# A gated GNN layer: the reset-gated product written into the PSUM bank of the candidate's input part

**Profiler page.** One profiled execution on the slowest core, in us unless ns is written; L12 is line 12 of the kernel. 1 busy time (PEld: TensorE's weight loads), 2 busy tenths in 40 slices (PEclk: granted clock), 3 DMA queues, 4 the chain that ended last, 5 costly groups with the idle time before them and its releaser, 6 DMA issues.

```text
span 1891.1 us, 22872 instructions
## 1 busy us (share of the span) xinstructions
PE 1874.5 (99%) x8792; PEld 869.6 (46%) x8792; DVE 1141.0 (60%) x1908; ACT 694.4 (37%) x978; POOL 64.0 (3%) x43
## 2 busy tenths in 40 slices
PE   7999999999999999999999999999999999999998
PEld 4444444444444444444444444444444444444444
DVE  5656575665756566565665655657566565655654
ACT  3433333333333333433333333333333333333342
POOL 1000000000000000000000000000000000000000
PEclk9999999999999999999999999999999999999999
DMA  4213232131321413213132221323213132141210
GB/s 146 80 37 95 51 84 61 22 104 40 89 55 22 111 33 100 50 38 94 40 89 55 71 57 39 94 50 83 60 24 100 44 86 58 22 111 33 56 29 28
DMA packets 259478, 120.14 MB, mean 64 GB/s; under 512 B 208768, under 2 KB 242816, under 8 KB 259456
## 3 DMA queue, kind: packets, MB, share of 16 engines
q1 hardware_dynamic: 259456, 119.85, 24.7%
HBM read 52.70 MB, written 16.78 MB: 37 GB/s over the span
## 4 chain that ended last, share of the span: by engine, by line
PE 97%; issue 1%; DVE 1%; DMA 0%; POOL 0%; ACT 0%; SPq 0%; DVEq 0%; POOLq 0%
PE agg_ps L701 9%; PE agg_ps L699 9%; PE r_ps L675 4%; PE z_ps L677 4%; PE in_ps L677 4%; PE r_ps L677 4%; PE z_ps L676 4%; PE r_ps L676 4%; PE in_ps L676 4%; PE in_ps L675 4%; PE z_ps L675 4%; PE r_ps L667 4%; PE z_ps L667 4%; PE hn_ps L667 4%; PE z_ps L666 4%; PE hn_ps L666 4%
## 5 line engine op out<-in xcount | busy, mean ns | idle before, releaser
L482 DVE SCALAR_TENSOR_TENSOR pre_sb<-hn_ps,bhn,r_sb 128x512 f32<-128x512 f32 x192 | 144.1, 751 | 326.5 <-ACT r_sb L357 324.3
L357 ACT ACTIVATE r_sb<-r_ps,bsum,gate_unscale 128x512 f32<-128x512 f32 x192 | 148.2, 772 | 445.7 <-PE r_ps L677 445.7
L361 ACT ACTIVATE n_sb<-pre_sb,bih_sb,gate_unscale 128x512 f32<-128x512 f32 x192 | 156.1, 813 | 382.4 <-DVE pre_sb L486 382.4
L699 PE MATMUL agg_ps<-mask,nat_hi 128*128 128x512 f16 x768 | 291.1, 379 | 1.3 <-ACT prod_sb L396 1.3
L701 PE MATMUL agg_ps<-mask,nat_lo 128*128 128x512 f16 x768 | 291.1, 379 | 0.0
L501 DVE TENSOR_TENSOR dif_sb<-z_sb,dif_sb 128x512 f32<-128x512 f32 x192 | 132.9, 692 | 86.5 <-ACT z_sb L364 72.8
L364 ACT ACTIVATE z_sb<-z_ps,bsum,gate_unscale 128x512 f32<-128x512 f32 x192 | 146.9, 765 | 67.3 <-PE z_ps L677 67.3
L368 ACT ACTIVATE hT_hi<-hT 128x512 f16<-128x512 f32 x128 | 80.6, 630 | 201.3 <-DVE hT L503 201.3
L486 DVE TENSOR_TENSOR pre_sb<-in_ps,pre_sb 128x512 f32<-128x512 f32 x192 | 132.8, 692 | 24.2 <-PE in_ps L677 7.8
L665 PE MATMUL hn_ps<-hT_hi,wh_hi 128*128 128x512 f16 x384 | 145.5, 379 | 1.9 <-issue 1.9
L675 PE MATMUL r_ps<-agg_hi,wx_hi 128*128 128x512 f16 x384 | 145.5, 379 | 0.4 <-DVE agg_lo L517 0.4
(11 more groups left out here) (100 smaller groups left out, 2679.8 us busy)
## 6 DMA issues: line engine op xcount, KB each, us to landing
adj_in<-adj SPq DMA_DIRECT2D x32, 1024.0 KB, 7.3
x_in<-x SPq DMA_DIRECT2D x32, 512.0 KB, 3.9
out<-x_out SPq DMA_DIRECT2D x32, 512.0 KB, 2.9
nat_hi<-hT_hi SPq DMA_TRANSPOSE x128, 2.4
nat_lo<-hT_lo SPq DMA_TRANSPOSE x128, 2.5
w_sb<-w_t SPq DMA_DIRECT2D x3, 256.0 KB, 4.8
wih_sb<-wih_t SPq DMA_DIRECT2D x2, 384.0 KB, 4.6
whh_sb<-whh_t SPq DMA_DIRECT2D x1, 768.0 KB, 7.5
```

Of the source, the lines that this page charges most:

```text
L357: act.activation(r_sb[:, j, :], r_ps[:, :], ACT.Sigmoid, bias=bsum[:, j:j + 1], scale=gate_unscale[:, 0:1]).then_inc(r_sig, 1)
L361: act.activation(n_sb[:, j, :], pre_sb[:, j, :], ACT.Tanh, bias=bih_sb[:, 2 * DC + j:2 * DC + j + 1], scale=gate_unscale[:, 0:1]).then_inc ...
L482: dve.scalar_tensor_tensor(out=pre_sb[:, j, :], in0=hn_ps[:, :], scalar=bhn[:, j:j + 1], in1=r_sb[:, j, :], op0=ALU.add, op1=ALU.mult).the ...
L699: pe.matmul(agg_ps[j][:, :], nat_hi[m][:, j, c, :], mask[m][:, c, :], start=c == 0, stop=False)
```

**Timings so far.**

- time before, median of 3 runs: 1893.22 us (1893.15 to 1893.42)
- profiled execution, time: 1892.86 us
- profiled execution, span: 1891.1 us
- PE busy: 1874.5 us (99%), 8792 matmuls
- DVE busy: 1141.0 us (60%)
- ACT busy: 694.4 us (37%)
- DVE, `pre_sb<-hn_ps,bhn,r_sb`, 192 of them: 144.1 us, mean 751 ns
- DVE, `pre_sb<-in_ps,pre_sb`, 192 of them: 132.8 us, mean 692 ns
- granted clock of TensorE: 0.998 of full speed

**Reference program.**

```python
def _gru_cell(inp, h, w_ih, w_hh, b_ih, b_hh):
    gi = inp @ w_ih.T + b_ih
    gh = h @ w_hh.T + b_hh
    i_r, i_z, i_n = jnp.split(gi, 3, axis=-1)
    h_r, h_z, h_n = jnp.split(gh, 3, axis=-1)
    r = jax.nn.sigmoid(i_r + h_r)
    z = jax.nn.sigmoid(i_z + h_z)
    n = jnp.tanh(i_n + r * h_n)
    return (1.0 - z) * n + z * h
...
A = (adj != 0).astype(x.dtype)          # adj: (32, 512, 512), x: (32, 512, 256)
h = jnp.maximum(_layernorm(x, axis=-1), 0.0)
for i in range(3):
    m = jnp.einsum('bnd,de->bne', h, weight[i])
    aggr = jnp.einsum('bst,bsd->btd', A, m)
    h = _gru_cell(aggr, h, w_ih, w_hh, b_ih, b_hh)
return x + h
```

**Change tried.** Before, DVE makes `(hn + bhn) * r` in SBUF (`pre_sb`), waits for the incoming part in `in_ps`, adds the two into `pre_sb`, and ACT takes the tanh of `pre_sb`. After, DVE writes `(hn + bhn) * r` into the bank `in_ps` itself, TensorE accumulates the incoming part onto it, and ACT takes the tanh of `in_ps`. The addition on DVE and `pre_sb` go. TensorE waits for the product (`gated`) before it starts the incoming part of a half, and that block is moved to the end of each half; ACT takes z's sigmoid ahead of the tanh. DVE writes a product only after the tanh of the half before has read the bank. At the start four small matmuls (`cover`) write the bank once.

```diff
@@ ACT, gates(p, q, j)
-                act.wait_ge(pre_ready, halves(p, q, j))
-                act.activation(n_sb[:, j, :], pre_sb[:, j, :], ACT.Tanh, bias=bih_sb[:, 2 * DC + j:2 * DC + j + 1],
-                               scale=gate_unscale[:, 0:1]).then_inc(n_tanh, 1)
                 act.wait_ge(z_ready, halves(p, q, j))
                 act.activation(z_sb[:, j, :], z_ps[:, :], ACT.Sigmoid, bias=bsum[:, DC + j:DC + j + 1],
                                scale=gate_unscale[:, 0:1]).then_inc(z_sig, 1)
+                act.wait_ge(in_ready, halves(p, q, j))
+                act.activation(n_sb[:, j, :], in_ps[:, :], ACT.Tanh, bias=bih_sb[:, 2 * DC + j:2 * DC + j + 1],
+                               scale=gate_unscale[:, 0:1]).then_inc(n_tanh, 1)
@@ DVE
-            def pre_n(p, q, j):
+            def pre_n(p, q, j, first):
 
                 dve.wait_ge(r_sig, halves(p, q, j))
                 dve.wait_ge(hn_ready, halves(p, q, j))
-                dve.scalar_tensor_tensor(out=pre_sb[:, j, :], in0=hn_ps[:, :], scalar=bhn[:, j:j + 1],
+                if j > 0:
+                    dve.wait_ge(n_tanh, halves(p, q, j - 1))
+                elif not (first and q == 0):
+                    dve.wait_ge(n_tanh, halves(p, q - 1, DC - 1))
+                else:
+                    dve.wait_ge(in_covered, 1)
+                dve.scalar_tensor_tensor(out=in_ps[:, :], in0=hn_ps[:, :], scalar=bhn[:, j:j + 1],
                                          in1=r_sb[:, j, :], op0=ALU.add, op1=ALU.mult).then_inc(gated, 1)
-                dve.wait_ge(in_ready, halves(p, q, j))
-                dve.wait_ge(gated, halves(p, q, j))
-                dve.tensor_tensor(pre_sb[:, j, :], in_ps[:, :], pre_sb[:, j, :], ALU.add).then_inc(pre_ready, 1)
@@ PE
-            def incoming(dst, l, g, start):
+            def incoming(dst, l, g, seeded=False):
 
                 cols = slice(g * P, (g + 1) * P)
                 for d in range(DC):
-                    pe.matmul(dst[:, :], wx_hi[:, l, d, cols], agg_hi[:, d, :], start=start and d == 0, stop=False)
-                    pe.matmul(dst[:, :], wx_lo[:, l, d, cols], agg_hi[:, d, :], start=False, stop=False)
+                    pe.matmul(dst[:, :], wx_hi[:, l, d, cols], agg_hi[:, d, :], start=False, stop=False,
+                              skip_group_check=seeded)
+                    pe.matmul(dst[:, :], wx_lo[:, l, d, cols], agg_hi[:, d, :], start=False, stop=False,
+                              skip_group_check=seeded)
                     last = pe.matmul(dst[:, :], wx_hi[:, l, d, cols], agg_lo[:, d, :], start=False,
-                                     stop=d == DC - 1)
+                                     stop=d == DC - 1, skip_group_check=seeded)
                 return last
+
+            def cover():
+
+                for c in range(SC):
+                    mm = pe.matmul(in_ps[:, c * P:(c + 1) * P], ident_h[:, :], ident_h[:, :], start=c == 0, stop=True,
+                                   skip_group_check=True)
+                mm.then_inc(in_covered, 1)
@@ PE, item(p, q, first, last)
                 if before:
-                    pe.wait_ge(pre_ready, halves(p, q - 1, DC - 1))
+                    pe.wait_ge(gated, halves(p, q - 1, DC - 1))
                 hidden(hn_ps, l, m, 2 * DC, True).then_inc(hn_ready, 1)
                 hidden(r_ps, l, m, 0, False)
                 if before:
                     pe.wait_ge(z_sig, halves(p, q - 1, DC - 1))
                 hidden(z_ps, l, m, DC, False)
                 pe.wait_ge(agg_hi_ready, halves(p, q, DC - 1))
                 pe.wait_ge(agg_lo_ready, halves(p, q, DC - 1))
-                incoming(r_ps, l, 0, False).then_inc(r_ready, 1)
+                incoming(r_ps, l, 0).then_inc(r_ready, 1)
+                incoming(z_ps, l, DC).then_inc(z_ready, 1)
+                pe.wait_ge(gated, halves(p, q, 0))
                 incoming(in_ps, l, 2 * DC, True).then_inc(in_ready, 1)
-                incoming(z_ps, l, DC, False).then_inc(z_ready, 1)
 
                 pe.wait_ge(r_sig, halves(p, q, 0))
                 hidden(r_ps, l, m, 1, False)
-                incoming(r_ps, l, 1, False).then_inc(r_ready, 1)
-                pe.wait_ge(gated, halves(p, q, 0))
+                incoming(r_ps, l, 1).then_inc(r_ready, 1)
                 hidden(hn_ps, l, m, 2 * DC + 1, True).then_inc(hn_ready, 1)
-                pe.wait_ge(pre_ready, halves(p, q, 0))
-                incoming(in_ps, l, 2 * DC + 1, True).then_inc(in_ready, 1)
                 pe.wait_ge(z_sig, halves(p, q, 0))
                 hidden(z_ps, l, m, DC + 1, False)
-                incoming(z_ps, l, DC + 1, False).then_inc(z_ready, 1)
+                incoming(z_ps, l, DC + 1).then_inc(z_ready, 1)
+                pe.wait_ge(gated, halves(p, q, 1))
+                incoming(in_ps, l, 2 * DC + 1, True).then_inc(in_ready, 1)
```

More of the change, by code:

```diff
@@ L120, in gnn_kernel @@
         n_sb = sb("n_sb", [P, DC, N], F32)
-        pre_sb = sb("pre_sb", [P, DC, N], F32)
         dif_sb = sb("dif_sb", [P, DC, N], F32)
@@ L186, in gnn_kernel @@
         gated = sem("gated")
-        pre_ready = sem("pre_ready")
+        in_covered = sem("in_covered")
         dif_ready = sem("dif_ready")
@@ L529, in item @@
                     ln_statistics(m)
-                pre_n(p, q, 0)
+                pre_n(p, q, 0, first)
                 if ahead:
@@ L554, in item @@
                     ln_scale(m)
-                pre_n(p, q, 1)
+                pre_n(p, q, 1, first)
                 if ahead:
@@ L709, in item @@
                     pe.wait_ge(wx_lo_ready, PER_LAYER)
+                    cover()
                 if first and q == 2 * l and l > 0:
```

**After the run.** Change in run time: +3.5%.

The changed kernel took 1958.41 us (median of 4 runs, 1958.09 to 1958.74), the kernel before 1893.18 us (4 runs). The ratio is 1.0346, 95% interval 1.0332 to 1.036: 65.2 us slower. The profiled executions say the same: span 1891.1 us before, 1956.3 us after.

A forecast was written before the change was run, and what follows sets the result against it. The prediction took TensorE to bound the kernel, at 97% of the chain that ended last. It summed 1893 + 55 (first halves) + 8 (second halves) + 1 (tail and covering matmuls) = 1957 us, range 1943 to 1972.

The forecast's parts named there:

- The deleted addition: One vector addition per half, removed from VectorE; it runs beside TensorE, so removing it was forecast to gain nothing.
- The first half's term: First half's input block waits for the gated product behind only the z block: 0.57 us late, 96 items, 55 us.
- The second half's term: Second half, items preparing the next pair: VectorE reaches the product late, some 0.25 us stall in 30 items, 8 us.
- The step that missed: Second half, items not preparing the next pair: VectorE has about a microsecond in hand, so no stall was counted.
- The term of 1 us for tail and covering matmuls: Kernel's end and start: a longer tail and four short matmuls at the start add 1 us together.
- The rivals: Follow-ups' other causes: new order, or PSUM write and accumulation; for small second-half gaps, TensorE's restart. No chances given.
- The forecast's way to no loss: First half: sigmoid and product fit behind z block, signals 0.47 us quicker than VectorE's record end; 1894 us; within 0.2%: 3%.

**Why the prediction was right.**

**The cause.** The kernel became 65.2 us slower (1893.18 to 1958.41 us) because TensorE, which ran without a pause, now has to wait for a sigmoid and a product behind a single block of six matmuls. A block covers 1.29 us; from the last r matmul's issue TensorE could go on only after 1041.14 - 1039.09 = 2.05 us, of which its own issue interval and the block of z cover 1.51 us. That leaves 0.53 to 0.54 us in each of 96 items, 51.4 us in the trace of the changed kernel. Both directions were shown: the kernel before, with the new order and this one wait, took 51.2 us more than with the new order alone (1946.15 against 1894.96 us); and the changed kernel with one more block put between r and the wait took 1906.38 us, beside 1892.53 us for the kernel before in those runs. It loses 13.9 us instead of 65.2, so 51.4 us come back.

**The deleted addition was worth nothing.** The forecast said so, since it ran beside TensorE. VectorE's busy time fell by 128 us and the kernel grew. Before, VectorE was busy for 60% of the span, and TensorE waited for it only at the start and at the end, 3.1 us in all. After, what TensorE waits for is the latency of one sigmoid and one product between two matmul blocks.

**The first half's term.** Forecast 0.57 us an item, 55 us; measured 0.53 us and 51.4 us. In the trace before, the product ended 0.47 us behind the time at which the input block would be due. Of the 0.1 us estimated on top for signal, weight load and store, only 0.06 us came: the product's record ended at 1041.08, TensorE's next matmul started at 1041.14, and the write into PSUM cost 8 ns (759 against 751). (The weight load of that matmul starts at 1041.13, with the restart; that of the last z matmul started at 1040.17, 0.22 us ahead of its matmul.) The step was right, and its size 3.6 us too large.

**The second half's term.** In the 30 items that prepare the next pair the forecast put mask and scale ahead of the second half's product, and 0.25 us of stall, 8 us; measured 0.28 us and 8.2 us. The cause was right, but its size does not follow from its own sum. From the start of the first half's input block to the second product's end it counted 2.3 + 5.6 = 7.9 us, against 7.8 us of matmuls: 0.1 us, or 0.2 us with the 0.1 us estimated for the restart. In the changed kernel the same stretch took 988.49 - 980.48 = 8.01 us: VectorE started 2.39 us after the block and not 2.3, as it began 0.1 us after the tanh's end, and needed 5.62 us from there. That the term came out at 8 us is in part luck. With the product moved ahead of the mask there, on top of the extra block, the kernel went from 1906.38 to 1897.89 us.

**The step that missed.** The forecast held that in the other items VectorE had about a microsecond in hand. In 64 of 66 it did: there the product ended 1.0 to 1.6 us before TensorE wanted it. Two of them, both in the first pair, had nothing in hand: VectorE also splits the next layer's weights there (1.8 us) ahead of the second half's product, and TensorE waited 1.7 and 1.5 us. These 3.2 us were missing from the sum, as were 1.4 us for the second matmul behind each of the 128 gaps, 0.01 us late. The term of 1 us for tail and covering matmuls was about right: the end took 1.5 us more, and the start, with the four covering matmuls in it, 0.4 us less. Against what was missing stood the 3.6 us by which the first half's term was too large, so that the total, 1957 us forecast for 1958.4 us measured, is a little nearer than its terms are.

**The rivals.** Neither order nor PSUM explains the loss. The order alone took 1894.96 us, 2.4 us over before. PSUM as the product's home and accumulation onto it were all still there in the kernel with the extra block and the product ahead of the mask, at 1897.89 us, with 3.2 of its remaining 5.4 us in the two gaps of the first pair. The forecast's way to no loss, TensorE going on before VectorE's record ends, did not occur: it went on 0.06 us after it. That VectorE's product is added to at all is in line with the Trainium skill, "PSUM — Partial Sum Buffer", section "The four PSUM rules": writes by VectorE neither set nor clear the bits that decide between adding and overwriting, and an earlier matmul's set bits make the next one add. In this kernel the four covering matmuls are there to set them, and the trace shows them once, at 34.9 us. No run here leaves them out.

**How the loss is read.** The waits view showed 38.5 us of TensorE waiting for the product, the trace's starts 62.8 us. A matmul's record is 0.38 us long while the next may start 0.216 us after it, so a gap is to be measured from start to start. The Trainium skill, "TensorE: Matmul & The Clock Gate", section "Step-by-step: what each phase is for", says that back-to-back matmuls are N cycles apart, and that only an isolated one shows its drain; at 512 columns and 2.4 GHz that is an estimate of 0.213 us by that page. The trace agrees, with 0.216 us between starts at a granted clock of 1.00.

**What to carry to other kernels.**

When one engine runs without a pause, work taken from another engine is worth nothing, and a new dependence of the busy engine on the others costs the latency of the round trip less what stands between. Before making a matmul block depend on another engine's result, add up that trip from the last matmul's issue (here 2.05 us) and put at least that much independent matmul work between; here one more block gave back 51 of 65 us. Look also at what stands ahead of the new producer in its own queue, item by item, the first iteration included.

**What the runs showed of the hardware.**

VectorE's product of 128x512 from PSUM took 759 ns into PSUM and 751 ns into SBUF, and ScalarE's tanh of that size took 777 ns from PSUM and 813 ns from SBUF: with the data in PSUM the two together were 28 ns shorter. The 96 pauses of half a microsecond did not lower TensorE's granted clock: it was 1.00 from 28 to 1948 us of the changed kernel's span, pauses and all. In both kernels it stood at 0.50 for 3.4 us near the start (from 24.7 us before, from 23.7 us after), while the weights were being prepared, and what differs is the end. A window of the kernel before (length, busy us with counts for PE, PEld, DVE, ACT and POOL, granted clock, DMA share, GB/s):

```profile
1886.00:1888.00 2.00, 0.80 (x8) 0.56 (x6) 1.29 (x2) 0.00 (x0) 0.00 (x0) 1.00 0.72 252
```

and two of the kernel after:

```profile
1949.00:1951.00 2.00, 0.75 (x4) 0.78 (x5) 1.10 (x2) 0.00 (x0) 0.00 (x0) 0.50 0.00 0
1951.00:1953.00 2.00, 1.19 (x6) 0.79 (x4) 1.38 (x2) 0.00 (x0) 0.00 (x0) 0.50 0.72 262
```

TensorE's last eight transposes, before:

```profile
1885.73 1.07 PE L657 MATMUL turn_ps<-ident_f,hT 128*128 128x128 f32 x8 [2.74 <-DVE x_out L476]
```

and after:

```profile
1950.25 1.94 PE L659 MATMUL turn_ps<-ident_f,hT 128*128 128x128 f32 x8 [3.54 <-DVE x_out L475]
```

They ran at full clock before, after 2.7 us of idle time, and at half (1.2 GHz) after the change, with 3.5 us of idle time in front of them: 1.94 us instead of 1.07 us. VectorE's last addition, which follows them, ended 1952.92 - 1950.25 = 2.67 us after the first of them began, and 1887.69 - 1885.73 = 1.96 us before: 0.7 us of the longer end. But the pause of 3.5 us does not decide it. The same eight transposes in the changed kernel with one more block ahead of the wait:

```profile
1898.66 1.45 PE L659 MATMUL turn_ps<-ident_f,hT 128*128 128x128 f32 x8 [3.53 <-DVE x_out L475]
```

and with the second half's product ahead of the mask as well:

```profile
1890.45 1.16 PE L659 MATMUL turn_ps<-ident_f,hT 128*128 128x128 f32 x8 [3.54 <-DVE x_out L475]
```

After the same pause these began at full clock, and the clock fell while they ran, at 1899.19 and 1891.29 us. In the changed kernel it had fallen at 1948.85 us, before they began. So up to 0.7 us of a time can hang on where this fall comes, and what sets that moment was not tested.
